# A state-space convolution and a low-rank-adapted projection, one core: parameters transposed before their arithmetic, start and first groups reordered

### Which function is being tuned?

```python
def cond_l0(u, log_dt, C, log_A_real, A_imag, D, length):       # u: (32, 64, 1024)
    dt = jnp.exp(log_dt)
    Cc = C[..., 0] + 1j * C[..., 1]
    A = -jnp.exp(log_A_real) + 1j * A_imag                       # 64 heads x 64 states
    dtA = A * dt[:, None]
    Ct = Cc * (jnp.exp(dtA) - 1.0) / A
    P = dtA[:, :, None] * jnp.arange(1024)
    K = 2.0 * jnp.einsum('hn,hnl->hl', Ct, jnp.exp(P)).real
    y = causal_convolution(u, K) + u * D[:, None]                # by FFT of length 2048
    return y * (jnp.arange(1024)[None, :] < length[:, None])[:, None, :]

def cond_l1(input, weight, bias, lora_A, lora_B, labeler_index):
    base = jnp.einsum('bsi,oi->bso', input, weight) + bias
    ax = jnp.einsum('bsi,bir->bsr', input, lora_A[labeler_index])
    return base + jnp.einsum('bsr,or->bso', ax, lora_B) * 0.5

x = x + cond_l0(x, ...)
x = x + cond_l1(x, ...)
```

### Which lines change?

Log_A_real, A_imag and C are loaded twice side by side (both halves of the 128 partitions after a transpose) and transposed first, straight from the loads; log_dt is broadcast to all partitions by its load. The exponentials, angles and coefficients are then computed in the states' layout and written into `par` by VectorE itself, with several dependent chains interleaved. The first input load is issued ahead of the weight loads, two weight blocks are loaded after the first shifted rows. Two low weight parts and the low part of lora_A go to GpSimd. Groups 0 and 1 of the pipeline are written out by hand on each engine, with the state sums, waves and splits of groups 1 to 4 at other places in each list; the state sum of group 2 comes behind the second projection part of group 0. The loop over later groups is the same.

```diff
-        p_w = [in_p_out, in_p_conv, in_p_out, in_p_conv, in_p_x, in_p_out, in_p_conv, in_p_x]
+        p_w = [in_p_out, in_p_conv, in_p_out, in_p_x, in_p_conv, in_p_out, in_p_out, in_p_out]
...
-            for g in range(2):
-                step(g, g % 2, g // 2)
...
-            sp.dma_start(lg[:, 0:N], log_A_real).then_inc(s_lg_in, 16)
-            sp.dma_start(ai[:, :], A_imag).then_inc(s_par_in, 16)
-            sp.dma_start(c_in[:, :, :], C).then_inc(s_par_in, 16)
-            load_w(0)
-            load_w(1)
+            sp.dma_start(rows_in[:, 0, :, :], log_A_real.unsqueeze(1).broadcast_to([H, 2, N])).then_inc(s_lg_in, 16)
+            sp.dma_start(rows_in[:, 1, :, :], A_imag.unsqueeze(1).broadcast_to([H, 2, N])).then_inc(s_par_in, 16)
             load_x(0, 0)
+            sp.dma_start(c_in[:, :, :, :], C.unsqueeze(1).broadcast_to([H, 2, N, 2])).then_inc(s_par_in, 16)
+            for ob in range(6):
+                load_w(ob)
             sp.dma_start(d_bc[:, :], D.partition_broadcast(NA)).then_inc(s_d_in, 16)
-            for ob in range(2, NB):
-                load_w(ob)
...
             sp.wait_ge(s_pad, 16)
             store_k(0)
             sp.wait_ge(s_w_tr[GH - 1], 1)
             load_t(0)
+            load_w(6)
+            load_w(7)
+            sp.dma_start(b_raw[:, :, :], lora_B.rearrange("(k p) r -> p k r", p=P)).then_inc(s_b_in, 16)
+            sp.dma_start(bias_p[:, :], bias.rearrange("(k p) -> p k", p=P), allow_slow_non_contiguous=True).then_inc(s_bias_in, 16)
+            store_k(1)
             sp.wait_ge(s_w_tr[6], 1)
             load_x(1, 1)
+            load_t(1)
             load_x(2, 0)
-            store_k(1)
-            load_t(1)
             load_x(3, 1)
             store_k(2)
+            load_t(2)
+            load_x(4, 0)
+            store_out(0, 0)
+            store_k(3)
+            load_t(3)
+            load_x(5, 1)
+            store_k(4)
+            store_out(1, 1)
             pipeline(sp, step)
...
+            def low_mid(ob):
+                pool.wait_ge(s_w_h, W_HIGH.index(ob) + 1)
+                cols = slice(AR + ob * P, AR + (ob + 1) * P)
+                nc.gpsimd.tensor_tensor(wt_l[:, :, cols], w_mid[ob], wt_h[:, :, cols].bitcast(F32), ALU.subtract).then_inc(s_w_l_mid, 1)
+
             add_identity(0)
             add_identity(1)
-            pool.wait_ge(s_par, 1)
             phase_parts(0)
-            for ob in range(2, 6):
+            for ob in range(2, 5):
                 add_identity(ob)
+            phase_parts(1)
+            add_identity(5)
             low_u(0, 0)
+            low_mid(0)
+            low_mid(1)
             add_identity(6)
             add_identity(7)
-            phase_parts(1)
+            pool.wait_ge(s_tl, GH)
+            nc.gpsimd.tensor_tensor(wt_l[:, :, 0:AR], a_raw[:, :, :], wt_h[:, :, 0:AR].bitcast(F32), ALU.subtract).then_inc(s_al, 1)
             low_b()
             phase_parts(2)
             low_u(1, 1)
             phase_parts(3)
+            low_u(2, 0)
+            phase_parts(4)
+            low_u(3, 1)
+            phase_parts(5)
             pipeline(pool, step)
...
-            act.dma_start(lg[:, N:N + 1], log_dt.rearrange("(h a) -> h a", a=1)).then_inc(s_lg_in, 16)
+            act.dma_start(log_dt_bc[:, :], log_dt.partition_broadcast(P)).then_inc(s_dt_in, 16)
...
-            high_w(0)
+            evacuate_x(0, 0)
             act.wait_ge(s_angle, 1)
             nc.scalar.activation(tmp[:, 8, :], tmp[:, 7, :], ACT.Sin, scale=TWO_PI).then_inc(s_sines, 1)
             nc.scalar.activation(tmp[:, 9, :], tmp[:, 7, :], ACT.Sin, scale=TWO_PI / 2).then_inc(s_sines, 1)
-            transposed_par(1, 0, 3)
             mid_w(0)
-            evacuate_x(0, 0)
             waves(0)
             decays(0)
-            high_w(1)
-            transposed_par(2, 3, 5)
             mid_w(1)
-            high_w(2)
-            high_w(3)
-            high_w(4)
+            act.wait_ge(s_w_mid, 2)
+            for ob in W_HIGH[:5]:
+                high_w(ob)
+            nc.scalar.activation(warm[:, :], zeros[:, 0:1], ACT.Sin)
+            waves(1)
+            decays(1)
+            act.wait_ge(s_a_in, 16 * LABELERS)
+            nc.scalar.activation(wt_h[:, :, 0:AR], a_raw[:, :, :], ACT.Copy).then_inc(s_ah, 1)
             high_w(5)
-            high_w(6)
-            high_w(7)
             for h in range(GH):
                 high_blocks(0, h)
-            act.wait_ge(s_a_in, 16 * LABELERS)
-            nc.scalar.activation(wt_h[:, :, 0:AR], a_raw[:, :, :], ACT.Copy).then_inc(s_ah, 1)
             act.wait_ge(s_b_in, 16)
             act.wait_ge(s_bias_in, 16)
             act.wait_ge(s_const, CONSTANTS)
             nc.scalar.activation(b_rep[:, :, 0:3:2, :].bitcast(F32R), b_raw[:, :, :].unsqueeze(2).broadcast_to([P, NB, 2, R]),
                                  ACT.Copy).then_inc(s_bh, 1)
             nc.scalar.activation(b_rep[:, :, 3, 0].bitcast(F32R), bias_p[:, :], ACT.Copy).then_inc(s_bh, 1)
-            waves(1)
-            decays(1)
-            act.wait_ge(s_b_tr, 1)
-            nc.scalar.activation(b4[:, :].rearrange("p (k o) -> p k o", o=P), in_p_out, ACT.Copy).then_inc(s_b4, 1)
+            high_w(6)
             copy_low_y(0, 0)
+            high_w(7)
             copy_low_y(0, 1)
+            act.wait_ge(s_w_l_mid, 2)
             evacuate_x(1, 1)
             high_x1(0, 0)
             high_blocks(1, 0)
             high_blocks(1, 1)
+            act.wait_ge(s_b_tr, 1)
+            nc.scalar.activation(b4[:, :].rearrange("p (k o) -> p k o", o=P), in_p_conv, ACT.Copy).then_inc(s_b4, 1)
+            high_blocks(1, 2)
+            high_blocks(1, 3)
+            copy_low_y(1, 0)
+            evacuate_ax(0)
+            copy_low_y(1, 1)
+            finish(0, 0, 0, 0)
             waves(2)
             decays(2)
-            high_blocks(1, 2)
-            high_blocks(1, 3)
+            high_x1(1, 1)
+            finish(0, 0, 0, 1)
+            evacuate_x(2, 0)
+            finish(0, 0, 0, 2)
+            waves(3)
+            decays(3)
+            for h in range(GH):
+                high_blocks(2, h)
+            copy_low_y(2, 0)
+            evacuate_ax(1)
+            copy_low_y(2, 1)
+            finish(1, 1, 0, 0)
+            waves(4)
+            decays(4)
+            high_x1(2, 0)
+            high_blocks(3, 0)
+            high_blocks(3, 1)
+            finish(1, 1, 0, 1)
+            evacuate_x(3, 1)
+            high_blocks(3, 2)
+            high_blocks(3, 3)
+            finish(1, 1, 0, 2)
             pipeline(act, step)
...
+            def do(ins):
+
+                steps[0] += 1
                 ins.then_inc(s_prep, 1)
-                dve.wait_ge(s_prep, chained[0])
-
-            def exponential(src, n, less_1, whole_):
-                x_, r, k, q = rr[:, 0:n], less_1, kk[:, 0:n], whole_
-                yield V.tensor_scalar(x_, src, -87.0, 88.0, ALU.max, ALU.min)
-                yield V.tensor_scalar(k, x_, 1 / math.log(2), MAGIC, ALU.mult, ALU.add)
-                yield V.tensor_scalar(k, k, -MAGIC, None, ALU.add)
-                yield V.scalar_tensor_tensor(r, k, -LN2_1, x_, ALU.mult, ALU.add)
-                yield V.scalar_tensor_tensor(x_, k, -LN2_2, r, ALU.mult, ALU.add)
-                V.tensor_scalar(pw[:, 0:n], k, 2.0 ** 23, 127 * 2.0 ** 23, ALU.mult, ALU.add)
-                yield V.tensor_scalar(q, x_, 1 / math.factorial(7), None, ALU.mult)
+                return steps[0]
+
+            def after(n):
+                dve.wait_ge(s_prep, n)
+
...
-            for ins in exponential(lg[:, :], N + 1, em[:, :], ex[:, :]):
-                link(ins)
...
-            ad, theta, theta_l, f, g_, turn = t(0), t(1), t(2), t(3), t(4), t(7)
-            hi, lo, whole_turns = t(5), t(6), t(8)
-            exp_ad = exponential(ad, N, e_m[:, :], e_x[:, :])
-            dve.wait_ge(s_par_in, 32)
-            V.tensor_scalar(ad, a, dt, -1.0, ALU.mult, ALU.mult)
-            link(V.tensor_scalar(theta, ai[:, :], dt, None, ALU.mult))
-
...
-            V.tensor_tensor(halves(1), twice(lo), twice(g_), ALU.add)
-            V.tensor_copy(halves(0), twice(hi))
-            V.tensor_copy(halves(2), twice(ad)).then_inc(s_z, 1)
...
+            dve.wait_ge(s_dt_in, 16)
+            for _ in range(4):
+                next(exp_dt)
+            dve.wait_ge(s_par_t, 1)
+            for _ in exp_dt:
+                next(exp_a, None)
+            after(ends[0])
+            n_theta = do(V.tensor_tensor(theta, p_par[:, 1, :], dt, ALU.mult))
+            V.tensor_copy(b_im[:, :], p_par[:, 1, :])
+            after(n_theta)
+            n_tf = do(V.tensor_copy(th_h[:, :], theta))
+            next(exp_a)
+            after(n_tf)
...
+            n_hi = do(V.tensor_scalar(par[:, 0, :], turn, MAGIC14, -MAGIC14, ALU.add, ALU.add))
+            n_w = do(V.tensor_scalar(whole_turns, turn, MAGIC, -MAGIC, ALU.add, ALU.add))
+            after(n_hi)
```

(281 more changed lines are left out.)

114 lines of the change are left out of this document (54 added, 60 removed).

### Where does the old version spend its time?

How to read it: one execution, slowest core, us unless ns; L and a number is a source line. 1 busy time by engine, 2 the same in 40 slices (tenths; PEclk the granted TensorE clock), 3 DMA queues, 4 the chain that set the end, 5 groups by cost and what they waited for, 6 DMA issues and landing times.

```text
span 457.6 us, 7515 instructions
## 1 busy us (share of the span) xinstructions
PE 393.8 (86%) x2701; PEld 387.4 (85%) x2701; DVE 311.4 (68%) x563; ACT 217.0 (47%) x307; POOL 95.0 (21%) x95
## 2 busy tenths in 40 slices
PE   0363280999999999999999999999999999999990
PEld 0252280999999999999999999999999999999990
DVE  6849679667786867787777777878687767363310
ACT  1276537345446554564547364736473737070201
POOL 2360304204030312222222222222222202020000
PEclk9757595799999999999999999999999999999997
DMA  5957251503526261616161617162616251611011
GB/s 152 224 114 197 86 185 44 179 10 110 169 95 183 70 206 58 219 53 218 57 218 58 210 65 210 67 200 70 205 65 203 68 179 72 174 58 47 1 46 46
DMA packets 25050, 55.95 MB, mean 122 GB/s; under 512 B 11464, under 2 KB 11720, under 8 KB 25032
## 3 DMA queue, kind: packets, MB, share of 16 engines
q1 hardware_dynamic: 24676, 55.69, 39.6%
q10 hardware_dynamic: 356, 0.02, 0.0%
HBM read 47.02 MB, written 8.68 MB: 122 GB/s over the span
## 4 chain that ended last, share of the span: by engine, by line
PE 84%; DMA 6%; ACT 5%; DVE 1%; SPq 1%; issue 1%; ACTq 0%; DVEq 0%
PE p_out L835 16%; PE p_out L836 15%; PE p_out L837 15%; PE p_conv L819 13%; PE p_conv L821 10%; DMA x_tok<-in_x 4%; PE p_conv L816 4%; PE p_conv L801 3%; PE p_conv L817 3%; PE p_out L856 2%; DMA t_raw<-k_rows 2%; PE p_k L828 1%; ACT L417 1%; PE p_conv L889 1%; ACT t_sb L436 1%
## 5 line engine op out<-in xcount | busy, mean ns | idle before, releaser
L835 PE MATMUL p_out<-wt_h,x_h 128*128 128x400 f32 (+1 forms) x384 | 133.7, 348 | 0.0
L836 PE MATMUL p_out<-wt_l,x_h 128*128 128x400 f32 (+1 forms) x384 | 132.2, 344 | 0.0
L837 PE MATMUL p_out<-wt_h,x_l 128*128 128x400 f32 (+1 forms) x384 | 131.7, 343 | 0.0
L821 PE MATMUL p_conv<-u,t_sb 128*128 128x256 f32 (+7 forms) x512 | 121.3, 252 | 0.0
L617 DVE TENSOR_TENSOR t_sb<-t_raw,t_sb 128x1024 fp32r<-128x1024 f32 x64 | 95.3, 1530 | 28.1 <-ACT t_sb L436 28.1
L821 PEld LDWEIGHTS p_conv<-u,t_sb 128*128 128x128 f32 x512 | 98.9, 193 | 0.0
L819 PE MATMUL p_conv<-u,t_sb 128*128 128x384 f32 (+5 forms) x384 | 91.9, 313 | 0.0
L348 POOL TENSOR_TENSOR u<-xt,u 128x1024 fp32r<-128x1024 f32 x16 | 38.4, 2398 | 178.9 <-ACT xt L430 178.9
L819 PEld LDWEIGHTS p_conv<-u,t_sb 128*128 128x128 f32 x384 | 73.7, 192 | 0.0
L835 PEld LDWEIGHTS p_out<-wt_h,x_h 128*128 128x128 f32 x384 | 72.9, 190 | 0.6
L836 PEld LDWEIGHTS p_out<-wt_l,x_h 128*128 128x128 f32 x384 | 72.8, 190 | 0.0
(11 more groups left out here) (156 smaller groups left out, 513.0 us busy)
## 6 DMA issues: line engine op xcount, KB each, us to landing
t_raw<-k_rows SPq DMA_DIRECT2D x64, 512.0 KB, 10.4
x_tok<-in_x SPq DMA_DIRECT2D x16, 512.0 KB
out_x<-out_sb SPq DMA_DIRECT2D x15, 512.0 KB
t_raw<-in_L_cond_weight SPq DMA_DIRECT2D x4, 512.0 KB, 13.0
w_in<-in_L_cond_weight SPq DMA_DIRECT2D x2, 512.0 KB, 20.0
a_raw<-in_L_cond_lora_A SPq DMA_DIRECT2D x5, 128.0 KB, 5.3
x_tok<-in_L_cond_weight SPq DMA_DIRECT2D x1, 512.0 KB, 21.0
out_sb<-in_L_cond_weight SPq DMA_DIRECT2D x1, 512.0 KB, 21.4
```

The costliest lines, as they stand in the source:

```text
L821: last = T.matmul(o, t_l, u_h, start=False, stop=(d == NB - 1))
L835: T.matmul(o, xh, wt_h[:, k, cols], start=(k == 0), stop=False)
L836: T.matmul(o, xh, wt_l[:, k, cols], start=False, stop=False)
L837: return T.matmul(o, xl, wt_h[:, k, cols], start=False, stop=(part == 0 and k == NB - 1))
```

### What were the times without the change?

| | |
|---|---|
| time, median of 3 | 460.11 us (458.37 to 462.44) |
| the profiled execution's own time | 459.41 us |
| its span in the profile | 457.6 us |
| TensorE busy | 393.8 us (86%) |
| VectorE busy | 311.4 us (68%) |
| ScalarE busy | 217.0 us (47%) |
| GpSimd busy | 95.0 us (21%) |
| chain that ended last | PE 84%, DMA 6%, ACT 5%, DVE 1% |

### What was predicted before the run?

TensorE was taken to bound the kernel from 80.9 us on. About 8 us from the group 2 gap and 13 from the start make 21, less 5 of waits, net about 17: 460.1 to 443 us, range 433 to 452.

### Faster or slower?

Change in run time: +4.5%.

| | before | after |
|---|---|---|
| time, median | 460.13 us | 480.09 us |
| ratio, 95% interval | | 1.0452 (1.0368 to 1.0537) |
| the profiled execution's own time | 459.41 us | 479.18 us |
| span in the profile | 457.6 us | 477.4 us |
| TensorE busy | 393.8 us | 402.8 us |

The change makes the kernel 4.5% slower; 443 us were forecast. TensorE's busy time grew by 9 us though it has all but the same products to make (2700 matmuls against 2701): more of them ran at the lower clock.

A forecast was written before the change was run, and what follows sets the result against it.

The forecast's parts named there:

- the start: Prologue to first convolution: first convolution near 42 us, 13 sooner; with the group 2 gap, projections of group 0 near 60.
- The second step: Waits before group 2's convolution and around the sums, as k of groups 2 and 3 comes late: 5 us given back.
- may start no sooner than before: First phases in the prologue: the chain begins with a transpose waiting for C behind the input load; no gain claimed there.
- About 8 us go when the sum of group 2 moves behind the projections: TensorE's 13.9 us wait before the state sum of group 2: about 8 us of it go (80.9 less 73.2).
- Product of wave and decay at 26 us, k at 29.5, blocks near 39, first convolution near 42: Prologue chain: product at 26 instead of 29.9, k 29.5 instead of 34.9, blocks 39 instead of 45.6, convolution 42 instead of 54.9.
- The second group's sines and sums no longer stand between that and the first convolution: Between the blocks (near 39 us) and the first convolution: this work is gone, so it starts near 42, 13 us sooner.
- 5 us given back: Groups 2 and 3: wave, sum, store, 7.3 us load and splits on one chain cost 5 us of TensorE waits.
- The way to lose that was named: Order of groups 1 to 4 starves TensorE: five gaps of 5 us, start gain 18, 467 us; slower by over 1%: 0.03.

### Why was the prediction wrong?

The prediction was 443 us, range 433 to 452; 480.09 were measured. It took what bounds the kernel rightly: behind the first projection the rest of the span, once waits and lost clock are taken off, is 374.0 to 374.8 us in all eight profiled kernels. It erred in when that work begins, which is the larger miss, and in what interrupts it.

**The step that failed** is the start. The projections of group 0 were to begin near 60 us, 21 us sooner than before. They began at 86.57, 5.1 us later than the 81.46 before: 26.6 us of the 37 us between forecast and measurement. The second step, 5 us given back to new waits, was too small: there were 9.8 us of waits and 4.1 us more lost to the clock, 8.9 us more than the sum had. Its working also slipped by one: 21 less 5 is 16, not 17.

**The main cause** of the slower kernel is the new start: the prologue and its loads. With the order of groups 0 and 1 put back in the changed kernel, and the prologue and loads as changed, the kernel took 476.85 us, 3.6% more than before (interval of the ratio 1.0322 to 1.0389), and the first projection began at 97.99 us. With C loaded ahead of the first input, the input of group 1 loaded early and GpSimd's phase parts put first as well, the kernel took 461.68 us, 0.6% above before: most of the loss is gone (15.2 us, or 13.6 by the two ratios). Three things hold the start, each shown by an edit:

- C is issued behind the first input load and landed 15.5 us after its issue, at 18.5 us; issued ahead of it, 5.3 us after (before, without the second copy, 3.2). The whole parameter chain waits for its transposes. The prediction named this wait and took it as costing nothing against before ("may start no sooner than before"), that is phases of group 0 from 16 us; they began at 25.6. The term was mis-sized by 10 us. With C first alone the first projection came 6.9 us sooner.
- The weight blocks are also behind the input load. Block 0 came to GpSimd at 19.7 us, and GpSimd's phase parts of group 0 stand behind its identity additions. This was not in the sum. It cost nothing while C was late and showed when C was early (VectorE stood 8.1 us); with the phase parts put first on top of the other edits and the old order, the time fell from 468.60 to 461.68 us.
- The input of group 1 shares a buffer with weight block 6, which the change loads and transposes late. It was issued at 66.4 us and landed at 79.5, and ScalarE copies it ahead of the high part of the residual of group 0. This was not in the sum either. Loaded early and alone, the first projection came 7.7 us sooner.

**The second cause** is the hand-made order of groups 0 and 1. Put alone on the kernel before it made it 2.4% slower (470.96 us, interval of the ratio 1.0179 to 1.0293). It begins the first projection sooner, at 74.65 instead of 81.46 us. But on ScalarE the sine and exponential of each of groups 2 to 4 now stand behind work that waits for TensorE itself (in the changed kernel the copy behind the last convolution of group 1, at 102.2 us, for group 2; the output behind the last update of group 0, at 119.3 us, for group 3), and the coefficients and the sum follow on one chain. TensorE waits 4.70 and 2.25 us before the sums of groups 2 and 3, in all 8.1 us, and loses 14.3 us to the granted clock against 2.1 before. In the changed kernel this order gives 11.4 us at the start and takes more than that back: with the old order both the waits and most of the lost clock go (0.0 and 2.8 us), and the time falls from 480.09 to 476.85.

The Trainium skill, in "DMA: Bandwidth & Descriptors", section "Queues, rings and completion order", says that on each DMA engine the descriptors of one ring are consumed in ring order. The trace agrees: issued behind the 512 KB input load, C came at 18.5 us, and in the kernel with C first that input load ended TensorE's wait at 19.1 us, so here the small load behind it came about when it did.

Step by step:

- "About 8 us go when the sum of group 2 moves behind the projections": right as to the place. Alone it gave 6.8 us at the start, in the changed kernel 11.4. It was spent again.
- "Product of wave and decay at 26 us, k at 29.5, blocks near 39, first convolution near 42": measured 38.0 and 43.6 us, ScalarE's first split of the blocks at 54.1, and 56.7. (By the rows named, k at 29.5 gives blocks at 40.2: they came 10.7 us behind k before.) With C, the input of group 1 and the GpSimd order mended (and the old order of groups) the product comes at 26.6 and k at 31.1. So up to there the chain is about as short as was thought, once its inputs are there in time.
- "The second group's sines and sums no longer stand between that and the first convolution": true of TensorE's list only. VectorE and ScalarE still have the phases and waves of group 1 and weight block 5 ahead of the blocks' splits, and the chain that ended last runs through them (ScalarE's wave of group 1 at 49.77 us in the changed kernel). From k, the sum of group 0 copied out, to the first convolution it took 13.2 us there, against 20.0 before and the 12.5 forecast; with all four edits it took 15.6, and the first convolution came at 46.7, not 42.
- "5 us given back" to waits: 9.8 us measured, near twice that. The clock lost behind them was not in the sum at all: 4.1 us beyond before in the changed kernel, 12.2 with the order alone.
- The way to lose that was named, an order that starves TensorE at the start of every group, with five gaps of 5 us and 467 us, came in kind but at less than half the size (9.8 us of waits), and it is not the larger part of the loss. It was given a chance of 3%, which was too little: ScalarE's list in the diff shows the waves behind work that waits for TensorE.

The parts don't add up one by one. C first, alone, gave nothing that can be told (479.97 us), and the input of group 1 early 2.5 us, within the spread; both began the first projection about 7 us sooner, and in the profiled executions most of it was lost again in clock while the new order stood. Both together with the old order gave 8.3 us on top of the old order alone (476.85 to 468.60); how much each of the two gave there was not separated. In these runs a sooner start showed in the time only where nothing interrupted TensorE behind it. Whether the hand-made order would pay on the mended start was not run.

What the low parts moved to GpSimd cost was not measured by itself. The kernel with all four edits (C first, input of group 1 early, old order, GpSimd's phase parts first) still has them and is 0.6% above before: that is all that they, the new parameter chain and the rest of the new prologue cost taken together. How gains and costs split among them is open.

What stays open: why the clock stays low so much longer in some executions than in others behind much the same waits (6.2 us lost in the changed kernel, 11.2 and 14.0 with the small edits to loads). The begin of the first projection, the waits, the lost clock and the rest were taken from one profiled execution of each kernel; with C first it was the fastest of four (476.40 us), with the order alone the slowest (473.05 us). The times are medians of four or more.

### What carries over to other kernels?

Where an engine runs without a gap, an order that takes a wait out ahead of it must be read for the waits that it puts behind: follow each list to the step that releases the input, and count the lead in us. A wait of 2 to 5 us in the middle of TensorE's run costs its own length and may cost clock behind it: in the kernel with the order alone, 8.1 us of waits were followed by 11.6 us of lost clock. A small load that a chain starts from is issued ahead of every large one, and an engine's list should not hold early work behind an unrelated load.

### What did the runs show of the hardware?

**The clock behind short waits.** In the kernel before with the new order of groups 0 and 1 alone, TensorE stood 4.7 us before 100.4 us and, but for one sum, some 3 us before 114.7 us. From 115 to 130 us it was busy without a gap (15.0 of 15.0 us) and the granted clock was 0.50, the lower of its two levels (1.2 of 2.4 GHz). Busy time of TensorE, its weight loads and the other engines in that stretch, then the clock, DMA share and GB/s:

```profile
115.00:130.00 15.00, 15.00 (x70) 15.00 (x69) 8.51 (x16) 0.75 (x3) 0.00 (x0) 0.50 0.41 126
```

I had not expected a stretch as long as that behind waits as short as these. Of the 14.3 us lost there, 2.7 come right behind the first projection, ahead of any of these waits, as 1.6 to 2.9 us do in every kernel here; 11.6 come behind the waits. In the changed kernel a wait of 4.70 us was followed by some 3.4 us at the lower level, and one of 2.06 us by none.

**VectorE beside GpSimd.** The change moves low parts from VectorE to GpSimd and places others elsewhere. Beside a long GpSimd operation some VectorE operations that are short otherwise take as long as it does. Timeline of the changed kernel, DVE and then POOL:

```profile
40.09 2.31 DVE L867 TENSOR_SCALAR d<-d_bc,at 32x64 f32<-32x64 f32 x1
...
45.18 2.39 DVE L651 TENSOR_SCALAR whole<-turns_h 128x384 f32<-128x384 f32 x1
...
110.16 2.30 DVE L676 TENSOR_TENSOR coef<-by_re,by_im 128x128 f32<-128x128 f32 x1
```

```profile
39.98 2.37 POOL L361 TENSOR_TENSOR u<-xt,u 128x1024 fp32r<-128x1024 f32 x1
...
44.62 2.73 POOL L415 TENSOR_TENSOR wt_l<-x,wt_h 128x1024 fp32r<-128x1024 f32 x1
...
109.99 2.33 POOL L361 TENSOR_TENSOR u<-xt,u 128x1024 fp32r<-128x1024 f32 x1
```

The first two take 0.23 and 0.36 us in the kernel before, the third 0.29 us in the sum of group 1 of the same kernel (at 59.15). The first ends with GpSimd's operation (42.40 and 42.35 us), the third too (112.46 and 112.32); and the third is the last step ahead of the sum of group 2, so some 2 of its 4.70 us of wait are this, by this reading. Only the second stands beside a part that the change moved to GpSimd. The third is there with the new order alone on the kernel before as well (2.31 us at 98.02, beside 2.33 us of GpSimd at 97.85), so it comes from the place in the order. The Trainium skill, in "SBUF — State Buffer", section "Who interferes with whom", says that the two engines share a pair of ports under an exclusive lock, that a VectorE instruction with two inputs in SBUF contends with a GpSimd instruction that reads SBUF, and, of VectorE's two-port modes, that whoever issues first has the pair for its whole instruction while the other blocks. The trace agrees: each of the three VectorE operations begins behind GpSimd's and ends within 0.3 us of its end. No run here moved GpSimd's low parts back, so what they cost in all was not measured.
